# Two GpSimd gather sequences put in another order, in a graph network kernel

### What is the reference?

```python
# adj: 2048 x 2048, sparse, with a diagonal; x: 2048 x 64
S = laplacian(adj)                       # adj * dinv[:, None] * dinv[None, :]
S = I + t0 * S + t1 * (S @ S)            # t = sigmoid(theta)
S = laplacian(S)
S = S * (rank of -S in its row < 4)      # the four largest entries of each row
x = layernorm(x + (S @ x) @ W0.T + b0)
x = layernorm(x + L1(x, adj))            # three more layers, each with one adj @ x
x = layernorm(x + L2(x, adj))
x = layernorm(x + L3(x, adj))
```

### What was edited?

Unit 0's index copy and its four piece gathers are issued as soon as the first half of the lists is there; its four row gathers follow once the rows are stored. The wait for the stores of the own pieces moves from GpSimd to ScalarE, ahead of unit 0's splits. In the loop, a block's four feature gathers, which stood behind all eight gathers of the unit and the copy of the next indices, now stand between the third slot's rows and the fourth slot's piece.

```diff
-            def gather_unit(v, h):
-
-                first = isinstance(v, int) and v == 0
+            def gather_piece(v, b, idx):
+
+                if not (isinstance(v, int) and v == 0):
+                    wait_apart(pool, listed_ready, v * UNIT + (b + 1 - UNIT))
+                pool.indirect_dma_start(
+                    out=listed_f[0:SLOT, b, :], out_offset=None, in_=adjT,
...
+            def gather_rows(v, b, idx):
+
+                if not (isinstance(v, int) and v == 0):
+                    if b < UNIT - 1:
+                        wait_apart(pool, slot_used[b], v)
+                    else:
+                        wait_apart(pool, tile_ready, v * CH)
...
+            def gather_unit(v, h, best_of=None):
+
                 wait_apart(pool, picked, v + 1)
                 for b in range(UNIT):
...
+                    if b == UNIT - 1 and best_of is not None:
+                        gather_best(best_of)
+                    gather_piece(v, b, picks[h])
+                    gather_rows(v, b, picks[h])
...
             pool.wait_ge(lists_ready, 1)
+            pick(0, 0)
+            pool.wait_ge(picked, 1)
+            for b in range(UNIT):
+                gather_piece(0, b, picks[0])
             pool.wait_ge(slots_zeroed, 1)
             pool.wait_ge(xw_stored, 16)
             for u in range(DEPTH):
                 pool.wait_ge(r_stored[u], 16 * turns[u])
-            for h in range(2):
-                pool.wait_ge(own_stored[h], 16 * KB // 2)
             pool.wait_ge(tp_ready[3], KB)
-            pick(0, 0)
-            gather_unit(0, 0)
+            for b in range(UNIT):
+                gather_rows(0, b, picks[0])
...
                 for h in range(2):
                     v = pair * 2 + h
-                    gather_unit(v, h)
+                    gather_unit(v, h, best_of=v - 2)
                     pick(v + 1, 1 - h)
-                    gather_best(v - 2)
...
+            for h in range(2):
+                act.wait_ge(own_stored[h], 16 * KB // 2)
             for b in range(UNIT):
                 split_listed(0, b)
```

More of the change, by code:

```diff
@@ L466, in _, with slots_of, pick @@
                 .then_inc(slots_zeroed, 1)
-            more = unit_count(pool)
-            units, total = more + 1, more * KB + KB
-            def pick(v, h):
+            def slots_of(v):
+                if isinstance(v, int) and v == 0:
+                    return 0
                 i = v // units
                 i = i if isinstance(i, int) else i.with_bounds(min_val=0, max_val=KB)
-                slot0 = i * KB + (v % units) * UNIT
+                return i * KB + (v % units) * UNIT
+            def pick(v, h):
+                slot0 = slots_of(v)
@@ L476, in pick @@
                 nc.gpsimd.tensor_copy(picks[h][:, :, :], lists[:, bass.ds(slot0, UNIT), :]).then_inc(picked, 1)
-            def gather_unit(v, h):
-                first = isinstance(v, int) and v == 0
+            def gather_piece(v, b, idx):
[3 more added lines that the diff above has]
+                    out=listed_f[0:SLOT, b, :], out_offset=None, in_=adjT,
+                    in_offset=bass.IndirectOffsetOnAxis(ap=idx[:, b, 0:1], axis=0),
+                ).then_inc(listed_loaded[b], 16)
@@ new lines, in gather_rows @@
+            def gather_rows(v, b, idx):
[4 more added lines that the diff above has]
+                        wait_apart(pool, tile_ready, v * CH)
+                pool.indirect_dma_start(
+                    out=slots[0:SLOT, b].rearrange("p u n -> p (u n)"), out_offset=None, in_=r_dram,
+                    in_offset=bass.IndirectOffsetOnAxis(ap=idx[:, b, 1:2], axis=0),
+                    bounds_check=N - 1, oob_is_err=False,
+                ).then_inc(r_loaded[b], 16)
@@ L517, in _ @@
                 pool.wait_ge(r_stored[u], 16 * turns[u])
-            for h in range(2):
-                pool.wait_ge(own_stored[h], 16 * KB // 2)
             pool.wait_ge(tp_ready[3], KB)
-            pick(0, 0)
-            gather_unit(0, 0)
+            for b in range(UNIT):
+                gather_rows(0, b, picks[0])
+            more = unit_count(pool)
+            units, total = more + 1, more * KB + KB
             pick(1, 1)
```

### What did one profiled run look like?

The page is one execution under the profiler, slowest core; times in us unless marked ns, Lnnn a source line. Parts: engine busy times, 40 slices in busy tenths (PEclk is TensorE's granted clock), DMA queues, the critical chain, the costliest instruction groups (busy, mean ns, idle before and its releaser), DMA issues.

```text
span 522.6 us, 14080 instructions
## 1 busy us (share of the span) xinstructions
PE 417.7 (80%) x5494; PEld 288.3 (55%) x5494; DVE 352.0 (67%) x838; ACT 153.9 (29%) x259; POOL 275.6 (53%) x337
## 2 busy tenths in 40 slices
PE   0884777878788999998899998998989924994991
PEld 0783767778785444444444444544444413893991
DVE  1553888879866266775786766768668766658746
ACT  4695878677343211011110111101111000111113
POOL 0555774767470557777677776777776250000000
PEclk9998555555555999999999998999999965897896
DMA  7979998885470898888978897887989000000001
GB/s 277 267 260 286 328 318 298 290 284 196 179 267 21 295 347 305 308 324 326 351 268 294 310 367 298 309 315 278 342 302 357 26 20 5 4 4 1 4 4 40
DMA packets 34486, 118.60 MB, mean 227 GB/s; under 512 B 13008, under 2 KB 19280, under 8 KB 21456
## 3 DMA queue, kind: packets, MB, share of 16 engines
q1 hardware_dynamic: 21120, 56.04, 32.4%
q0 software_dynamic: 13312, 61.75, 31.7%
HBM read 110.56 MB, written 18.87 MB: 248 GB/s over the span
## 4 chain that ended last, share of the span: by engine, by line
DMA 24%; PE 23%; DVE 19%; issue 15%; POOL 9%; ACT 6%; SPq 2%; DVEq 1%; POOLq 1%; ACTq 0%
DMA listed_f<-adjT,picks 7%; PE bank L1129 7%; PE bank L1131 7%; PE bank L1130 7%; DMA slots<-adj 5%; DMA gathered<-xw,gather_idx 5%; DMA row<-adj 4%; POOL slots L494 4%; DVE slots L729 4%; POOL gathered L508 3%; ACT slots L565 3%; POOL listed_f L485 2%; DMA r_pairs<-slots 2%; PE bank L1328 1%; DVE row L927 1%
## 5 line engine op out<-in xcount | busy, mean ns | idle before, releaser
L1129 PE MATMUL bank<-slots,listed 128*128 128x512 f16 x256 | 97.0, 379 | 0.0
L1130 PE MATMUL bank<-slots,listed 128*128 128x512 f16 x256 | 97.0, 379 | 0.0
L1131 PE MATMUL bank<-slots,listed 128*128 128x512 f16 x256 | 97.0, 379 | 0.0
L1187 PE MATMUL bank<-ident,slots 128*128 128x128 f16 x512 | 59.6, 310 | 41.5 <-ACT slots L565 40.5
L494 POOL DMA_INDIRECT slots<-r_pairs,picks x64 | 66.0, 1031 | 42.2 <-PE bank L1131 21.7
L1187 PEld LDWEIGHTS bank<-ident,slots 128*128 128x128 f16 x512 | 51.8, 145 | 45.1 <-ACT slots L565 29.8
L485 POOL DMA_INDIRECT listed_f<-adjT,picks x64 | 62.2, 972 | 22.3 <-issue 15.5
L508 POOL DMA_INDIRECT gathered<-xw,gather_idx x60 | 57.1, 952 | 26.0 <-issue 14.8
L626 ACT ACTIVATE listed<-listed_f,t_scaled 128x128 f16<-128x128 f32 x64 | 25.2, 400 | 104.1 <-DMA listed_f<-adjT,picks 100.9
L881 DVE SCALAR_TENSOR_TENSOR listed<-listed_f,t_scaled,listed 128x128 f16<-128x128 f32 x64 | 21.4, 350 | 46.1 <-ACT listed L626 42.5
L1129 PE MATMUL bank<-slots,at 128*128 128x64 f16 x512 | 50.1, 198 | 2.6 <-DVE slots L1045 2.6
(11 more groups left out here) (199 smaller groups left out, 984.9 us busy)
## 6 DMA issues: line engine op xcount, KB each, us to landing
r_pairs<-slots SPq DMA_DIRECT2D x16, 1024.0 KB, 9.6
slots<-r_pairs SPq DMA_DIRECT2D x16, 1024.0 KB
slots<-adj SPq DMA_DIRECT2D x10, 1024.0 KB, 8.5
row<-adj SPq DMA_DIRECT2D x6, 1024.0 KB, 7.0
listed_f<-adjT SPq DMA_DIRECT2D x16, 64.0 KB, 9.8
own_pairs<-listed SPq DMA_DIRECT2D x16, 64.0 KB, 9.3
own_l<-own_pairs SPq DMA_DIRECT2D x16, 64.0 KB
listed_f<-adjT,picks POOLq DMA_INDIRECT x64
```

The lines of the kernel that those rows point to most:

```text
L1129: nc.tensor.matmul(acc, lhs_hi, rhs_hi, start=start, stop=False, skip_group_check=skip)
L1130: nc.tensor.matmul(acc, lhs_hi, rhs_lo, start=False, stop=False, skip_group_check=skip)
L1131: return nc.tensor.matmul(acc, lhs_lo, rhs_hi, start=False, stop=stop, skip_group_check=skip)
L1187: ins = nc.tensor.transpose(banks[t][:, :].bitcast(F16)[:, bass.ts(k, P)], nat[u][:, part, bass.ts(h * KB // 2 + k, P)], ident16[:, :])
```

### How long did it take before?

| | |
|---|---|
| median of 3 runs | 520.39 us (517.36 to 522.79) |
| the profiled execution | 524.35 us, span 522.6 us |
| PE busy | 417.7 us (80%) |
| VectorE busy | 352.0 us (67%) |
| GpSimd busy | 275.6 us (53%) |
| from 200 to 300 us | PE 92.06, VectorE 72.57, GpSimd 75.38 us busy, granted clock 1.00, DMA share 0.85 |
| ScalarE idle before the split of unit 0's fourth piece | 0.91 us, ended by the piece's gather |
| GpSimd's first gather | issued at 142.87 us |

### What did the forecast say?

GpSimd was taken to set the loop's pace at 15.9 us a block; a 19.9 us ring would move block 14's feature gathers from 417 to 472, rounded to about +51 us: 570 us, 8 in 10 between 553 and 586.

### Faster or slower?

Slower: a run takes 11.7% more time than it did.

The changed kernel takes 579.5 us (median of 4 runs, 578.75 to 587.25) against 518.88 us of the kernel before (4 runs, 515.86 to 522.79): 1.117 times as long, 95% interval 1.111 to 1.123. The kernel before had a median of 519.82 us beside the first four experiments and of 521.38 us beside the last two. The two profiled executions, 524.35 and 578.83 us, lie 54.5 us apart.

A forecast was written before the change was run, and what follows sets the result against it.

The forecast's parts named there:

- a ring through GpSimd, the DMA, ScalarE and VectorE: Loop: indices, four feature gathers, fourth piece, its split, choice, next indices wait on each other, 19.9 us a block.
- The lap: One row block round the loop's ring: 0.6 + 5.1 + 14.2 = 19.9 us, above GpSimd's own 15.3 us of work.
- a landing of 4.5 us: Fourth piece in the loop: 4.5 us taken, as on the chain of waits, in place of 6.2 us.
- No slack: Loop: VectorE already idles 2.09 us for the fourth piece's split, so no slack absorbs the ring's 19.9 us.
- The sum: Whole kernel: about +51 us from the longer laps, 570 us predicted.
- the rounding from 55 to 51 us: Loop's added time, rounded down to about +51 us because an emptier DMA queue should land pieces a little sooner.
- The last step of the kernel before: End of the loop's feature gathers, after block 13's at 403.6: taken as longer than the 15.9 us a block.
- Its 417 us: Start of block 14's feature gathers in the kernel before, against 472 forecast after the change.
- A gain of 0.9 us: Unit 0: ScalarE's split no longer waits for the fourth piece, 0.9 us gained.

The follow-up runs named there:

- the first four experiments: Unit 0's early gathers alone, 519.56 us; changed kernel with fourth piece ahead, 529.52; with fourth split behind hand-over, 529.05; with two feature gathers moved back, 529.65.
- the last two: Changed kernel with the copy of the next indices ahead of the fourth slot's rows: with fourth piece ahead of feature gathers, 524.88 us; without, 582.41 us.

### Why was the prediction right in its cause and short in its sum?

**The main cause: a ring through GpSimd, the DMA, ScalarE and VectorE.** The changed kernel is slower because each row block now waits for a closed ring of 19.68 us. The prediction said that feature gathers ahead of a unit's fourth piece close this ring, since they wait for indices that VectorE hands over only after a choice that waits for that very piece. The runs show it. From feature gathers to feature gathers a row block takes 19.68 us in the changed kernel; before it was (420.8 - 196.8 - 3.75) / 14 = 15.73 us, by the first and last of the 60 feature gathers, less the 3.75 us from the first to the last of one block's four. Over 14 laps the difference is 55 us, and the two profiled executions differ by 54.5 us. Opening the ring on either side brought about 50 us back: with only the fourth piece put ahead of the feature gathers the kernel took 529.5 us, and with GpSimd's program left as changed and only the split of that piece put behind the hand-over, 529.1 us, against 579.5 us.

**The lap: right.** The prediction's sum was 0.6 us to the first gather, 5.1 us of four gathers, and 14.2 us from the piece's issue to the next indices with a landing of 4.5 us: 19.9 us. Measured were 19.68 us. In one lap taken apart (292.38 to 313.53 us, 21.15 us), everything but the landing of 6.01 us is 15.14 us, with 0.76 us and not 0.6 us from the handed-over indices to the first gather; the mean landing is then 19.68 - 15.14 = 4.54 us, and read from the 14 laps one by one it is 4.5 us. Here some luck helped: single landings ran from 3.0 to 6.1 us, and so single laps from 18.2 to 21.2 us, while the 4.5 us came from a single landing of the kernel before. The row of the piece's gather itself shows only 0.94 us. The Trainium skill, "Perfetto Trace Analysis", section "DMA Instruction — SWDGE (GPSIMD)", says that the profiler's end of such an instruction is the end of descriptor generation and not of the data's move; the trace agrees, with 0.94 us in the row and 6.01 us until ScalarE could read the piece.

**No slack: right.** The prediction argued that VectorE already idled 2.09 us for the fourth split, so that a later piece moves the choice at once. That wait became 7.93 us in the lap taken apart, and GpSimd waited 2.2 to 5.4 us for indices ahead of every block's feature gathers in the loop but the first.

**The sum: 9.5 us short (570 against 579.5 us).** The step that failed is the rounding from 55 to 51 us, on the ground that an emptier DMA queue lands pieces sooner: the mean landing of 4.54 us was no shorter than the 4.5 us that the sum already had. Without it the forecast is 520.4 + 55 = 575 us. The rest goes with the difference between runs: the lap of before was read from an execution of 524.35 us, 4 to 5 us over the median of that kernel, while the one of after, 578.83 us, lies at its median. An execution of 517.29 us with the loop in its old order took 218.5 us from its first to its last feature gather, that is laps of (218.5 - 3.75) / 14 = 15.34 us; against these, 14 laps of 19.68 us lose 61 us, as the medians do (579.5 - 518.9). The last step of the kernel before, which the prediction called the longer one, was its shortest: 417.03 - 403.60 = 13.43 us against 15.9 us, as none of a unit's eight gathers stands in it. Its 417 us is right even so.

**Unit 0: not settled.** A gain of 0.9 us was forecast, because ScalarE's split no longer waits for unit 0's fourth piece. With this part alone the kernel took 519.56 us, 0.999 times the kernel before (0.995 to 1.003), an interval too wide to show or to exclude a gain of 0.9 us. In the trace of the whole change that wait is gone, yet the splits start at 158.68 us instead of 156.50 us: ScalarE waited 10.81 us for TensorE, which had stood still for 3.20 us at 147 us with no wait that the profile shows. In the run with this part alone that pause was 1.5 us and the splits started at 154.44 us. The splits' start varies by more than the gain forecast.

**Not seen: the copy of the next indices.** Between two units' gathers GpSimd copies the next unit's indices. Before, the feature gathers stood behind the copy; now a gather follows that needs it, and waits 0.93 us. In the changed kernel this is hidden, as GpSimd waits for indices anyway: with the copy moved ahead and the ring kept, the kernel took 582.4 us, 1.118 times the kernel before, where the changed kernel took 1.117 times. With the ring open, by the fourth piece put ahead of the feature gathers, the kernel still took 1.014 times the kernel before (1.007 to 1.022), so mending the ring alone does not bring all of the time back. The copy is a part of what is left: with it moved as well, most laps fell from 16.1 to 16.3 us to 15.3 to 15.5 us and the ratio to 1.006 (1.002 to 1.010), though the intervals of the two ratios overlap.

### What carries over to other kernels?

Before a wait is moved up in an in-order engine's program, follow what stands behind it until it either ends or comes back: here the fourth piece feeds the choice that feeds the wait, and though the features gathered belong to a block two units back, the lap became 19.68 us where GpSimd's own work takes 15.3 us, as the shortest laps with the ring open do. A lap is the sum of all its terms, the landing of a gather (4.5 us) and not only its row (0.94 us) among them. Leave something useful between a small copy and the first gather that reads it.

### What did the runs show that was not expected?

TensorE's clock fell inside the loop. TensorE waited 0.7 to 5.5 us a lap (3.5 us in the mean) for VectorE's finished block, and behind each of the longer waits it ran a part of the next products at half rate. From its timeline, and then windows of 1 us around it (length, busy us of PE, PEld, DVE, ACT, POOL, granted clock, DMA share, GB/s):

```profile
253.65 0.23 PE L1146 MATMUL bank<-x_mem,at 128*128 128x64 f16 x1 [4.99 <-DVE x_mem L983]
```

```profile
251.00:252.00 1.00, 0.00 (x0) 0.00 (x0) 0.69 (x3) 0.08 (x1) 0.00 (x0) 0.57 0.93 393
...
255.00:256.00 1.00, 1.00 (x24) 1.00 (x22) 1.00 (x3) 0.00 (x0) 0.70 (x2) 0.50 0.06 25
...
257.00:258.00 1.00, 1.00 (x4) 0.41 (x3) 0.62 (x3) 0.00 (x0) 0.92 (x1) 0.51 0.15 33
258.00:259.00 1.00, 1.00 (x6) 0.42 (x5) 0.10 (x1) 0.00 (x0) 0.69 (x2) 1.00 0.14 33
```

The granted clock fell while TensorE waited, was 0.50 until near 258 us and 1.00 after it, that is 1.2 and 2.4 GHz; over 200 to 300 us it was 0.91 where the kernel before had 1.00. The Trainium skill, "TensorE: Matmul & The Clock Gate", Part 1, names these two levels, the lower one for an idle engine; the trace agrees, with 0.57 in the window from 251 us, in which TensorE ran nothing. No step of the ring is TensorE's, so no time is seen to be lost to it; no run tested it.

The landing of one and the same gather of 64 KB varied from 3.0 to 6.1 us between laps in the loop of the changed kernel. It goes with the load of the next own block's rows (1 MB), which SyncE issues once TensorE is through with the own block. Two of these loads, from SyncE's timeline, and the pieces of the same two laps, from the chain of waits (start us, landing us):

```profile
260.53 0.33 SPq L397 DMA_DIRECT2D slots<-r_pairs  x1
298.01 0.33 SPq L397 DMA_DIRECT2D slots<-r_pairs  x1
```

```profile
259.57 2.96 DMA listed_f<-adjT,picks
...
297.44 5.93 DMA listed_f<-adjT,picks
```

Where the load was issued 0.96 us behind the piece, the landing took 2.96 us; where it was issued 0.57 us behind, 5.93 us. In 8 of the 14 laps the load was issued between 0.9 us ahead of the piece and 0.6 us behind it, and the landing, until ScalarE could read the piece, took 4.5 to 6.1 us; in the other 6 it came 0.96 us or more behind, or no block was left to load, and the landing took 3.0 to 3.9 us. With two of the four feature gathers ahead of the fourth piece the load always came 1.7 us or more behind it, or not at all, and the landing took 2.8 to 4.3 us. With the ring closed and only the copy of the indices moved, it was 4.7 to 6.4 us where the load came up to 0.7 us behind the piece, and 2.9 to 3.4 us where it came 0.8 us or more behind or not at all. That the load is the cause is not shown, as no run moved it; through it the clock of TensorE could act on the lap after all.
